# One indirect store instead of sixteen for the pad blocks of a top-2 expert layer

## The chip, the cores and the metric

The kernel runs on one core of one Trainium2 chip. The metric is the device time of one execution in microseconds, the median of three runs. Profiles are of single executions.

## The reference

The input `x` is 128 graphs of 128 nodes with 128 features. A graph layer (layer norm, four scaled self-products chosen by an adjacency number, a sigmoid, a weighted sum of the nodes, a bias) is added to `x`; then a mixture-of-experts layer is added to that:

```python
x = x + _L0_gnn_ref(_layernorm(x), adj, a0, a1, a2, a3, bias)
# _L0_ffn_ref, for all 16384 rows (tokens), 16 experts, the 2 best of them for each token
probs = softmax(einsum('bsd,de->bse', x, gate_w) + gate_b)
top_probs, top_idx = top_k(probs, 2)            # then divided by their sum
hidden = silu(x @ w1[e]) * (x @ w2[e])          # 128 -> 256
out    = sum over the 2 experts of  gate * (hidden @ w3[e])   # 256 -> 128
x = x + _L0_ffn_ref(_layernorm(x), ...)
```

The kernel computes only the two chosen experts of each token.

## The kernel before, in words

`xs` (in the profile `dispatched`) is a DRAM table of rows of 130 float32 words (520 bytes): 128 features, the number of the row of `y` where the result belongs, and the gate. Each of the 16 experts owns a region of CAP = 16384 + 128 rows in it. `y` (in the profile `expert_rows`) takes the gated results, two rows for each token, and behind them rows that nobody reads.

Work goes in two streams that are interleaved in one order, written by hand, `ORDER`, which all five engines walk:

- 32 groups `u` of four graphs each. For every group the graph layer, the norm, the gate, the counting of rows for each expert (`run[:, e]`, the next free row of expert `e`, the same on all partitions), and steps D0 to D3: eight indirect stores from GpSimd (L442), each of 128 rows of `xs`, one row for each partition.
- 271 tiles of 128 rows of `xs`, each of one expert. For tile `c`, in the steps called F, SyncE loads the 128 rows into `xg` (L380), TensorE transposes them (L573), multiplies by `w1` and `w2` (L585), VectorE multiplies (L1017), TensorE transposes that (L577) and multiplies by `w3` (L596), ScalarE applies the gate (L704), and GpSimd stores the rows indirectly into `y` (L457). Eight F steps belong to each group; the load of a tile stands four F steps ahead of its store. A load waits for the store of the tile 16 before it, whose buffer it takes.

Which tiles there are is known only while the kernel runs: complete tiles are listed as they fill. After the last group (u = 31) each expert has a last, partly filled tile. Its free rows must hold something that can be computed and be stored harmlessly: the pad rows. They are zeros with a row number behind the 2 x 16384 real rows of `y`. For this, step PADS of group 31, which stands between the F steps 1 and 2 of the round u' = 34:

- VectorE copies new row numbers into `padx` (a tile of 128 partitions x 16 x 130 words, L1000) and computes `pslot[p, e] = run[e] + p` (L1001);
- GpSimd issues 16 indirect stores (L448 to L451), store `e` writing 128 rows, one for each partition, at `run[e]` and behind it.

SyncE waits for all sixteen before its first tile load of the round u' = 35, tile 232 (L376). That load is followed by the first of the early sums: SyncE loads eight rows of `y` for each partition, 512 KB (L310), between the tile loads, when the stores of tiles 0 to 223 have landed. VectorE adds them to `x`, ScalarE stores the result. 20 of the 32 groups go this way beside the tiles 232 to 270, the other 12 after the last tile.

At the start GpSimd fills constants (L405 to L431) and counts them in the semaphore `s_c`; TensorE waits for all 17 (L467), VectorE's `constants` too (L1027). The pad rows are also stored once, directly, at the start (L350).

Each queue works in order: what stands behind a waiting instruction on its engine waits too.

Of the kernel before, what the change touches and what calls it, by code (L numbers as in the profile page):

```python
# [6 lines left out]
G, P, D = 128, 128, 128  # L7
E, HID = 16, 256
# [28 lines left out]
ALU = mybir.AluOpType  # L37
# [4 lines left out]
U32 = mybir.dt.uint32  # L42
I32 = mybir.dt.int32
X = mybir.AxisListType.X


def build(nc, x, adj, a0, a1, a2, a3, bias, gate_w, gate_b, w12d, w3d, out):
    xs = nc.dram_tensor("dispatched", [XS_ROWS, ROW], F32, kind="Internal").ap()
    y = nc.dram_tensor("expert_rows", [Y_ROWS, D], F32, kind="Internal").ap()

    with ExitStack() as ctx:
        def sb(name, shape, dt=F32):
            return ctx.enter_context(nc.sbuf_tensor(name, shape, dt))
# [4 lines left out]
        def sem(name):  # L58
            return ctx.enter_context(nc.semaphore(name))
# [34 lines left out]
        run = sb("run", [P, E + 1])  # L94
# [6 lines left out]
        padx = sb("padx", [P, E, ROW])  # L101
        padi = sb("padi", [P, E], I32)
        padi2 = sb("padi2", [P, E], I32)
        pslot = sb("pslot", [P, E], U32)

        part = sb("part", [P, E + 1])
        full = [sb(f"full{b}", [P, E + 1]) for b in range(2)]
# [29 lines left out]
        iop = sb("iop", [P, 1])  # L137
# [10 lines left out]
        s_c = sem("pool_constants")  # L148
# [27 lines left out]
        s_so = sem("slot_steps")  # L176
# [5 lines left out]
        s_padi = sem("pad_slots")  # L182
        s_pads = sem("pads_stored")
# [18 lines left out]
        def wait(eng, s, count):  # L202

            if not isinstance(count, int) or count > 0:
                eng.wait_ge(s, count)

        def apart(eng):


            eng.sem_inc(s_apart, 1)  # L210
# [60 lines left out]
        def has(s, c):  # L271

            return not isinstance(s, int) or 0 <= 2 * TPG * s + c < TILES
# [12 lines left out]
        SO = 5  # L286
# [10 lines left out]
        def _(sp):  # L297
# [55 lines left out]
            def body(step, s, b, c):  # L353
                u = s * 2 + b
                if step == "LOAD":
                    if not (isinstance(s, int) and u + 2 >= GROUPS):

                        wait(sp, s_adjb, u + 1)
                        apart(sp)
                        load_adj(u + 2, b)  # L360
                    if not (isinstance(s, int) and u + 3 >= GROUPS):

                        wait(sp, s_x[1 - b], (s + b) * 16 + 16)
                        apart(sp)
                        load_x(u + 3, 1 - b)
                if step == "F" and has(s, c):
                    if (c + TPG * LAG) % TPG == 0:

                        if not (isinstance(s, int) and u - 3 > GROUPS):
                            wait(sp, s_list, u - 3)  # L370
                            apart(sp)
                            wait(sp, s_d0[b], (s - 1) * (GB * 16))
                            apart(sp)
                            wait(sp, s_d1[b], (s - 1) * (GB * 16))
                        if isinstance(s, int) and u == GROUPS + 3:
                            sp.wait_ge(s_pads, 16 * E)  # L376

                    row = sp.value_load(tiles[0:1, 1, bass.ds(tile(s, c), 1)], min_val=0, max_val=XS_ROWS // P - 1)
                    wait(sp, s_y[c % YRING], 16 * lap(s, c - RING, YRING))
                    sp.dma_start(xg[c % RING][:, :], xs[bass.ds(row * P, P), :]).then_inc(s_xg[c % RING], 16)  # L380
                if step == "F" and isinstance(s, int):
                    early_load(tile(s, c))
# [20 lines left out]
        @block.gpsimd  # L403
        def _(pool):
            nc.gpsimd.memset(ident[:, :], 0.0).then_inc(s_c, 1)  # L405
            nc.gpsimd.memset(identb[:, :], 0.0).then_inc(s_c, 1)
            nc.gpsimd.memset(tri[:, :], 1.0).then_inc(s_c, 1)
            nc.gpsimd.memset(ones[:, :], 1.0).then_inc(s_c, 1)
            nc.gpsimd.memset(padx[:, :, :], 0.0).then_inc(s_c, 1)
            nc.gpsimd.memset(bias3[:, :], 0.0).then_inc(s_c, 1)  # L410
            nc.gpsimd.iota(ioe[:, :], pattern=[[1, E]], base=0, channel_multiplier=0,
                           allow_small_or_imprecise_dtypes=True).then_inc(s_c, 1)
            nc.gpsimd.iota(iop[:, :], pattern=[[0, 1]], base=0, channel_multiplier=1,
                           allow_small_or_imprecise_dtypes=True).then_inc(s_c, 1)
            nc.gpsimd.iota(run[:, :], pattern=[[CAP, E + 1]], base=0, channel_multiplier=0,
                           allow_small_or_imprecise_dtypes=True).then_inc(s_c, 1)
            nc.gpsimd.iota(full[1][:, :], pattern=[[CAP // P, E + 1]], base=0, channel_multiplier=0,
                           allow_small_or_imprecise_dtypes=True).then_inc(s_c, 1)
            nc.gpsimd.memset(one17[:, :], 1.0).then_inc(s_c, 1)
            nc.gpsimd.iota(tok[:, :].rearrange("p (u c g) -> p u c g", c=2, g=GB),  # L420
                           pattern=[[2 * P * GB, GROUPS], [1, 2], [2, GB]], base=0, channel_multiplier=2 * GB).then_inc(s_c, 1)
            nc.gpsimd.iota(padi[:, :], pattern=[[P, E]], base=2 * TOKENS, channel_multiplier=1).then_inc(s_c, 1)
            nc.gpsimd.iota(padi2[:, :], pattern=[[P, E]], base=2 * TOKENS + E * P, channel_multiplier=1).then_inc(s_c, 1)
            pool.wait_ge(s_c, 14)
            nc.gpsimd.affine_select(out=ident[:, :], in_=ident[:, :], compare_op=ALU.not_equal, fill=1.0,
                                    base=0, pattern=[[-1, P]], channel_multiplier=1).then_inc(s_c, 1)
            nc.gpsimd.affine_select(out=identb[:, :], in_=identb[:, :], compare_op=ALU.not_equal, fill=1.0,
                                    base=0, pattern=[[-1, P]], channel_multiplier=1).then_inc(s_c, 1)

            nc.gpsimd.affine_select(out=tri[:, :], in_=tri[:, :], compare_op=ALU.is_gt, fill=0.0,  # L430
                                    base=0, pattern=[[1, P]], channel_multiplier=-1).then_inc(s_c, 1)  # L431

            def body(step, s, b, c):
                u = s * 2 + b
                if step in ("D0", "D1", "D2", "D3"):
                    if step == "D0":

                        pool.wait_ge(s_hx, u + 1)
                        pool.wait_ge(s_gate, u + 1)
                        apart(pool)  # L440
                    for n in range(2 * int(step[1]), 2 * int(step[1]) + 2):
                        nc.gpsimd.indirect_dma_start(  # L442
                            out=xs[:, :], out_offset=bass.IndirectOffsetOnAxis(ap=slot[b][:, n:n + 1], axis=0),
                            in_=hx[b][:, n * ROW:(n + 1) * ROW], in_offset=None).then_inc((s_d0 if n < GB else s_d1)[b], 16)
                if step == "PADS" and isinstance(s, int) and u == GROUPS - 1:

                    pool.wait_ge(s_padi, 2)
                    for e in range(E):  # L448
                        nc.gpsimd.indirect_dma_start(  # L449
                            out=xs[:, :], out_offset=bass.IndirectOffsetOnAxis(ap=pslot[:, e:e + 1], axis=0),  # L450
                            in_=padx[:, e, :], in_offset=None).then_inc(s_pads, 16)  # L451
                if step == "F" and has(s, c - DEPTH):

                    o = c - DEPTH
                    wait(pool, s_yo, tile(s, o) + 1)
                    apart(pool)
                    nc.gpsimd.indirect_dma_start(  # L457
                        out=y[:, :],
                        out_offset=bass.IndirectOffsetOnAxis(ap=xg[o % RING][:, D:D + 1].bitcast(U32), axis=0),
                        in_=yo[o % YRING][:, :], in_offset=None).then_inc(s_y[o % YRING], 16)  # L460

            program(pool, body)


        @block.tensor
        def _(pe):
            pe.wait_ge(s_c, 17)  # L467
            pe.wait_ge(s_small, 16 * 7)

            def body(step, s, b, c):  # L470
# [259 lines left out]
        def _(dve):  # L730
            v = nc.vector
# [235 lines left out]
            def body(step, s, b, c):  # L967
                u = s * 2 + b
# [28 lines left out]
                if step == "PADS" and isinstance(s, int) and u == GROUPS - 1:  # L997

                    dve.wait_ge(s_dummy, 16)
                    v.tensor_copy(padx[:, :, D:D + 1].bitcast(U32), padi2[:, :]).then_inc(s_padi, 1)  # L1000
                    v.tensor_scalar(pslot[:, :], run[:, 0:E], iop[:, 0:1], None, ALU.add).then_inc(s_padi, 1)  # L1001
                if step == "MASK":
                    wait(dve, s_adjb, u + 1)
                    wait(dve, s_sel, u * KINDS)
# [16 lines left out]
            def constants():  # L1021
# [2 lines left out]
                v.memset(taili[:, :], 0).then_inc(s_cv, 1)  # L1024
                yield

                dve.wait_ge(s_c, 17)  # L1027
                v.tensor_copy(padx[:, :, D:D + 1].bitcast(U32), padi[:, :]).then_inc(s_pad0, 1)
                yield
                dve.wait_ge(s_small, 16 * 7)  # L1030
# [62 lines left out]
```

## Time and profile before

| | us |
|---|---|
| median of three runs | 831.06 (830.33 to 832.76) |
| the profiled execution, its own time | 824.37 |
| its span, first to last instruction | 822.6 |
| TensorE matmuls busy | 718.4 (87%) |
| VectorE busy | 587.2 (71%) |
| ScalarE busy | 590.2 (72%) |
| GpSimd busy | 546.7 (66%) |
| mean granted TensorE clock | 0.951 |

In what follows PE is TensorE (PEld its weight loads), DVE is VectorE, ACT ScalarE, POOL GpSimd, SP SyncE. "L449" is line 449 of the kernel. An instruction's row gives its start and its duration, and in brackets how long its engine sat idle before it and what ended that. For an indirect store, the duration on POOL is the making of the transfer; "DMA to landing" is the time from its issue until the data has landed and the semaphore is told.

### The profile page before, as it was taken

The numbers are of one execution on the slowest core, as the hardware profiler recorded it, in microseconds if no ns is written. First come the engines' busy times: TensorE is split into PE (matmuls) and PEld (weight loads), VectorE is DVE, ScalarE is ACT, GpSimd is POOL, SyncE is SP. The second block draws the span as 40 slices with busy tenths as digits, with TensorE's granted clock in tenths as the row PEclk, the third lists the DMA queues.
The fourth block names the chain that finished last, engine by engine and source line by source line (L and its number), as shares of the span: only waits on it lengthen the run. The fifth ranks groups of instructions, "written<-read, shape, count | busy, mean of one in ns | idle before, by whom it ended". The sixth has DMA issues, their size and how long they took to land.

```text
span 822.6 us, 24018 instructions
## 1 busy us (share of the span) xinstructions
PE 718.4 (87%) x5035; PEld 564.2 (69%) x5068; DVE 587.2 (71%) x2840; ACT 590.2 (72%) x1426; POOL 546.7 (66%) x564
## 2 busy tenths in 40 slices
PE   5787799999999999999999999999999794199930
PEld 4687777778777777777777777777777463166620
DVE  6688888787878787878787878788877441055636
ACT  3566588888888888888888888888886553067720
POOL 2034557777777777777777777777777777757630
PEclk9899999999999999999999999999999887599975
DMA  8612233333333333333333333333222222399958
GB/s 293 211 47 85 70 105 95 104 99 105 105 103 103 103 103 103 103 103 103 103 103 103 103 103 103 103 106 93 81 75 80 78 79 66 89 295 320 304 183 353
DMA packets 78258, 104.10 MB, mean 127 GB/s; under 512 B 16000, under 2 KB 52864, under 8 KB 77936
## 3 DMA queue, kind: packets, MB, share of 16 engines
q1 hardware_dynamic: 56208, 59.06, 25.7%
q0 software_dynamic: 17376, 35.90, 12.1%
q10 hardware_dynamic: 4608, 8.39, 2.7%
q8 instruction: 26, 0.43, 0.2%
q14 instruction: 40, 0.33, 0.1%
HBM read 57.97 MB, written 45.32 MB: 126 GB/s over the span
## 4 chain that ended last, share of the span: by engine, by line
PE 67%; POOL 9%; issue 8%; DMA 4%; DVE 3%; SPq 0%; ACT 0%; DVEq 0%; POOLq 0%; ACTq 0%
PE bH L585 24%; PE bO L596 12%; PE bE L489 12%; PE bXH L577 6%; POOL expert_rows L457 4%; PE bXH L573 4%; PE bE L501 3%; PE bR L517 3%; POOL dispatched L442 3%; DMA al_h2T<-expert_rows 2%; POOL dispatched L449 2%; PE bE L509 1%; PE bT L477 1%; DMA xg<-dispatched 1%; DMA dispatched<-hx,slot 1%
## 5 line engine op out<-in xcount | busy, mean ns | idle before, releaser
L442 POOL DMA_INDIRECT dispatched<-hx,slot x256 | 249.9, 976 | 139.5 <-issue 86.1
L457 POOL DMA_INDIRECT expert_rows<-yo,xg x271 | 275.9, 1018 | 100.3 <-issue 78.8
L585 PE MATMUL bH<-w,xh 128*128 x542 | 282.0, 602 | 3.0 <-issue 2.3
L596 PEld LDWEIGHTS bO<-w3s,xh 128*128 128x128 f32 x1084 | 162.6, 192 | 139.5 <-issue 137.8
L1017 DVE TENSOR_TENSOR hid<-sl,bH 128x256 f32<-128x256 f32 x271 | 112.1, 414 | 140.8 <-ACT sl L700 128.0
L696 ACT ACTIVATE xh<-bXH 128x384 f32<-128x384 f32 (+1 forms) x274 | 131.9, 482 | 53.6 <-PE bXH L577 44.6
L596 PE MATMUL bO<-w3s,xh 128*128 x1084 | 168.0, 278 | 2.6 <-ACT yo L704 1.5
L700 ACT ACTIVATE sl<-bH 128x256 f32<-128x256 f32 x271 | 103.4, 382 | 69.5 <-PE bH L585 63.9
L489 PE MATMUL bE<-sc,hT 128*128 128x128 f32 x1024 | 139.9, 281 | 1.3 <-ACT sc L624 1.0
L489 PEld LDWEIGHTS bE<-sc,hT 128*128 128x128 f32 x1024 | 127.7, 196 | 3.6 <-ACT sc L624 2.4
L704 ACT ACTIVATE yo<-bO,xg 128x128 f32<-128x128 f32 x271 | 99.5, 367 | 23.2 <-PE bO L596 9.8
L573 PE MATMUL bXH<-ident,xg 128*128 128x128 f32 x271 | 77.9, 287 | 35.8 <-DMA xg<-dispatched 34.4
L577 PE MATMUL bXH<-ident,hid 128*128 128x128 f32 x542 | 104.9, 276 | 0.0
L858 DVE COPY_PREDICATED sel_lk<-mask,bE 128x512 f32<-128x512 uint16 x96 | 70.2, 731 | 38.2 <-PE bE L489 37.7
L585 PEld LDWEIGHTS bH<-w,xh 128*128 128x128 f32 x542 | 82.6, 193 | 6.8 <-issue 6.8
L624 ACT ACTIVATE sc<-bT,acol 128x512 f32<-128x512 f32 x128 | 82.6, 685 | 0.0
L577 PEld LDWEIGHTS bXH<-ident,hid 128*128 128x128 f32 x542 | 67.7, 142 | 1.2
L628 ACT ACTIVATE hx<-xall,nmr,rs 128x128 f32 (+1 forms) x128 | 55.6, 484 | 16.3 <-DVE nmr L792 13.0
L573 PEld LDWEIGHTS bXH<-ident,xg 128*128 128x128 f32 x271 | 40.9, 151 | 38.0 <-issue 34.0
L749 DVE BATCH_NORM_STATS2 st<-xall 128x6 f32 (+1 forms) x256 | 55.3, 275 | 5.0 <-DMA xall<-in_x 4.7
L628 ACT ACTIVATE hN<-xall,nmr,rs 128x128 f32 (+1 forms) x128 | 55.9, 491 | 2.7 <-DVE nmr L792 2.7
L501 PE MATMUL bE<-hN,al_h2T 128*128 128x128 f32 x256 | 35.3, 282 | 12.3 <-ACT al_h2T L676 11.0
(110 smaller groups left out, 883.9 us busy)
## 6 DMA issues: line engine op xcount, KB each, us to landing
xg<-dispatched SPq DMA_DIRECT2D x271, 65.0 KB
xall<-in_x SPq DMA_DIRECT2D x32, 256.0 KB
adji<-in_adj_t SPq DMA_DIRECT2D x32, 256.0 KB
sc<-expert_rows SPq DMA_DIRECT2D x16, 512.0 KB, 5.6
out_x<-xall ACTq DMA_DIRECT2D x32, 256.0 KB
expert_rows<-yo,xg POOLq DMA_INDIRECT x271, 2.2
w<-in_w SPq DMA_DIRECT2D x1, 4096.0 KB, 15.3
dispatched<-hx,slot POOLq DMA_INDIRECT x256, 2.3
```

The lines of the kernel that those rows point to most:

```text
L442: nc.gpsimd.indirect_dma_start(out=xs[:, :], out_offset=bass.IndirectOffsetOnAxis(ap=slot[b][:, n:n + 1], axis=0), in_=hx[b][:, n * ROW:(n ...
L457: nc.gpsimd.indirect_dma_start(out=y[:, :], out_offset=bass.IndirectOffsetOnAxis(ap=xg[o % RING][:, D:D + 1].bitcast(U32), axis=0), in_=yo ...
L489: last = nc.tensor.matmul(bE[:, k % 2, g * P:(g + 1) * P], hT[:, g * P:(g + 1) * P], sc[:, k, g * P:(g + 1) * P], start=True, stop=True)
L573: last = nc.tensor.transpose(bXH[:, 0:P], xg[x_ % RING][:, 0:D], ident[:, :])
L577: last = nc.tensor.transpose(bXH[:, (1 + h) * P:(2 + h) * P], hid[t_ % 2][:, h * P:(h + 1) * P], ident[:, :])
L585: nc.tensor.matmul(bH[h_ % 2][:, :], xh[h_ % 2][:, 0:P], w12[:, bass.ds(e * (2 * HID), 2 * HID)], start=True, stop=True).then_inc(s_hp, 1)
L596: last = nc.tensor.matmul(bO[:, 0:D], xh[(c - 1) % 2][:, (1 + h) * P:(2 + h) * P], w3s[:, bass.ds(e * (2 * D) + h * D, D)], start=(h == 0) ...
L628: return nc.scalar.activation(into, xall[:, bass.ds(u * (GB * D) + g * D, D)], ACT.Identity, bias=nmr[:, n:n + 1], scale=rs[:, n:n + 1])
L696: nc.scalar.activation(xh[c % 2][:, lo:hi], bXH[:, lo:hi], ACT.Copy).then_inc(s_xh, 1)
L700: nc.scalar.activation(sl[h_ % 2][:, :], bH[h_ % 2][:, 0:HID], ACT.Silu).then_inc(s_sl, 1)
L704: nc.scalar.activation(yo[o_ % YRING][:, :], bO[:, 0:D], ACT.Copy, scale=xg[o_ % RING][:, D + 1:D + 2]).then_inc(s_yo, 1)
L1017: v.tensor_tensor(hid[h_ % 2][:, :], sl[h_ % 2][:, :], bH[h_ % 2][:, HID:2 * HID], ALU.mult).then_inc(s_hid, 1)
```

## The change

Where sixteen stores wrote one row for each of 128 indices, one store writes 16 consecutive rows (8320 bytes) for each of 128 indices. Partition `p` serves expert `p // 8`, and within its 128 pad rows the sixteen that begin at `run[p // 8] + 16 * (p % 8)`. All 16 x 130 words of the partition in `padx` go there. The rows written are the same ones; which pad row lands in which place differs.

The index of each partition is computed from two new constants: `pown[p, e]`, 1 where `e = p // 8` and else 0, and `pskip[p, e] = 16 p - 128 e`. VectorE adds `pskip` to `run`, multiplies by `pown`, sums over `e` and casts, four instructions each waiting for the one before, in the place of the one of before. GpSimd makes the constants at the start with one memset, one iota and two affine selects, the last behind a further wait, so that `s_c` counts 21. SyncE waits for 16 counts of `s_pads` instead of 256.

```diff
-        pslot = sb("pslot", [P, E], U32)
+        pslot = sb("pslot", [P, 1], U32)
+        pfirst = sb("pfirst", [P, 1])
+        pown = sb("pown", [P, E])
+        pskip = sb("pskip", [P, E])
+        prun = sb("prun", [P, E])
@@ SyncE, first load of the round after the pads
-                            sp.wait_ge(s_pads, 16 * E)
+                            sp.wait_ge(s_pads, 16)
@@ GpSimd, constants
+            nc.gpsimd.memset(pown[:, :], 1.0).then_inc(s_c, 1)
+            nc.gpsimd.iota(pskip[:, :], pattern=[[-P, E]], base=0, channel_multiplier=E,
+                           allow_small_or_imprecise_dtypes=True).then_inc(s_c, 1)
...
-            pool.wait_ge(s_c, 14)
+            pool.wait_ge(s_c, 16)
...
+            nc.gpsimd.affine_select(out=pown[:, :], in_=pown[:, :], compare_op=ALU.is_ge, fill=0.0,
+                                    base=0, pattern=[[-(P // E), E]], channel_multiplier=1).then_inc(s_c, 1)
+            pool.wait_ge(s_c, 20)
+            nc.gpsimd.affine_select(out=pown[:, :], in_=pown[:, :], compare_op=ALU.is_ge, fill=0.0,
+                                    base=P // E - 1, pattern=[[P // E, E]], channel_multiplier=-1).then_inc(s_c, 1)
@@ GpSimd, PADS
-                    pool.wait_ge(s_padi, 2)
-                    for e in range(E):
-                        nc.gpsimd.indirect_dma_start(
-                            out=xs[:, :], out_offset=bass.IndirectOffsetOnAxis(ap=pslot[:, e:e + 1], axis=0),
-                            in_=padx[:, e, :], in_offset=None).then_inc(s_pads, 16)
+                    pool.wait_ge(s_padi, 5)
+                    nc.gpsimd.indirect_dma_start(
+                        out=xs[:, :], out_offset=bass.IndirectOffsetOnAxis(ap=pslot[:, 0:1], axis=0),
+                        in_=padx[:, :, :].rearrange("p e r -> p (e r)"), in_offset=None).then_inc(s_pads, 16)
@@ TensorE, at its start, and VectorE's constants()
-            pe.wait_ge(s_c, 17)
+            pe.wait_ge(s_c, 21)
@@ VectorE, PADS
-                    v.tensor_scalar(pslot[:, :], run[:, 0:E], iop[:, 0:1], None, ALU.add).then_inc(s_padi, 1)
+                    wait(dve, s_so, u * SO + SO)
+                    v.tensor_tensor(prun[:, :], run[:, 0:E], pskip[:, :], ALU.add).then_inc(s_padi, 1)
+                    dve.wait_ge(s_padi, 2)
+                    v.tensor_tensor(prun[:, :], prun[:, :], pown[:, :], ALU.mult).then_inc(s_padi, 1)
+                    dve.wait_ge(s_padi, 3)
+                    v.tensor_reduce(pfirst[:, :], prun[:, :], X, ALU.add).then_inc(s_padi, 1)
+                    dve.wait_ge(s_padi, 4)
+                    v.tensor_copy(pslot[:, :], pfirst[:, :]).then_inc(s_padi, 1)
```

## Rows read from the trace of the kernel before

**Rows 1.** The page's 40 slices of 20.6 us, busy tenths.

```profile
PE   5787799999999999999999999999999794199930
POOL 2034557777777777777777777777777777757630
```

**Rows 2.** SyncE's waits over the span: total us, times, longest.

```profile
SPq L376 <- DMA dispatched<-padx,pslot: 27.9, 1, 27.9
```

**Rows 3.** Timeline of PE: start, us, instruction, idle before.

```profile
687.59 0.61 PE L596 MATMUL bO<-w3s,xh 128*128 x4
715.00 0.45 PE L573 MATMUL bXH<-ident,xg 128*128 128x128 f32 x1 [26.80 <-DMA xg<-dispatched]
...
719.45 0.30 PE L573 MATMUL bXH<-ident,xg 128*128 128x128 f32 x1 [1.28 <-DMA xg<-dispatched]
```

**Rows 4.** Timeline of SyncE's queue around the restart.

```profile
712.92 0.33 SPq L380 DMA_DIRECT2D xg<-dispatched  x1
715.13 0.34 SPq L310 DMA_DIRECT2D sc<-expert_rows  x1
716.25 1.43 SPq L380 DMA_DIRECT2D xg<-dispatched  x2
```

**Rows 5.** Timeline of POOL, 690 to 713 us.

```profile
690.76 0.97 POOL L449 DMA_INDIRECT dispatched<-padx,pslot  x1 [0.31 <-issue]
692.03 0.96 POOL L449 DMA_INDIRECT dispatched<-padx,pslot  x1 [0.30 <-issue]
...
709.82 0.97 POOL L449 DMA_INDIRECT dispatched<-padx,pslot  x1 [0.30 <-issue]
711.10 0.96 POOL L457 DMA_INDIRECT expert_rows<-yo,xg  x1 [0.30 <-issue]
712.37 0.97 POOL L457 DMA_INDIRECT expert_rows<-yo,xg  x1 [0.30 <-issue]
```

**Rows 6.** Line 449: ns min/median/max, first and last start; landing times.

```profile
L449 POOL DMA_INDIRECT dispatched<-padx,pslot x16: 963/967/970, 690.8 to 709.8; - x16
...
DMA to landing us min/median/max: 2.3/2.4/2.6
```

**Rows 7.** DMA in 690:712 us: packets, MB, share of 16 engines.

```profile
q0 software_dynamic: 553, 1.13, 15.6%
```

**Rows 8.** DMA in 794:822 us: GB/s in 40 slices.

```profile
GB/s 0 94 269 410 410 322 199 275 415 357 225 278 342 392 413 410 418 404 401 421 416 404 357 404 424 392 413 404 421 413 407 413 424 383 386 269 319 6 199 176
```

**Rows 9.** Landing of the 512 KB loads of line 310, 712:722 us.

```profile
DMA to landing us min/median/max: 3.3/3.7/4.0
```

**Rows 10.** The same line, 712:790 us.

```profile
DMA to landing us min/median/max: 3.3/5.2/6.2
```

**Rows 11.** Landing of the 65.0 KB tile loads, tile xg, whole span.

```profile
DMA to landing us min/median/max: 2.2/2.2/5.9
```

**Rows 12.** Line 350, the direct store of all pad rows: landing.

```profile
DMA to landing us min/median/max: 20.5/20.5/20.5
```

**Rows 13.** Timeline of DVE, 670 to 690 us.

```profile
672.27 0.17 DVE L824 TENSOR_TENSOR cp<-cp,step_row 128x16 f32<-128x16 f32 x1
672.48 0.19 DVE L827 TENSOR_REDUCE er<-cp 128x2 f32<-128x32 f32 x1
...
676.93 0.23 DVE L1001 TENSOR_SCALAR pslot<-run,iop 128x16 uint32<-128x16 f32 x1
678.41 0.42 DVE L1017 TENSOR_TENSOR hid<-sl,bH 128x256 f32<-128x256 f32 x1 [1.25 <-ACT sl L700]
```

**Rows 14.** The start of POOL and of PE.

```profile
5.93 0.29 POOL L430 TENSOR_SCALAR_AFFINE_SELECT tri<-tri 128x128 bf16<-128x128 bf16 x1
...
7.14 1.23 PE L530 MATMUL bH<-identb,ones 128*128 128x128 bf16 x10 [7.14 <-DMA gw<-in_gate_w]
9.36 1.12 PE L477 MATMUL bT<-ident,hN 128*128 128x128 f32 x4 [0.99 <-ACT hN L628]
```

**Rows 15.** Windows: length, busy PE to POOL, granted clock, DMA share, GB/s.

```profile
655.20:657.00 1.80, 1.71 (x5) 1.22 (x6) 0.00 (x0) 0.49 (x1) 1.49 (x2) 0.50 0.52 147
...
662.00:663.00 1.00, 1.00 (x4) 0.53 (x3) 0.00 (x0) 0.29 (x1) 0.69 (x2) 0.50 0.29 67
...
717.50:718.00 0.50, 0.50 (x5) 0.48 (x3) 0.00 (x0) 0.38 (x1) 0.50 (x1) 0.74 1.01 399
```

**Rows 16.** Window from the second tile's start to the last tiles.

```profile
719.45:787.00 67.55, 66.32 (x358) 44.99 (x358) 40.55 (x79) 47.77 (x118) 44.03 (x40) 1.00 0.90 292
```

More of the change, by code:

```diff
@@ L1025, in constants @@
                 yield
-                dve.wait_ge(s_c, 17)
+                dve.wait_ge(s_c, 21)
                 v.tensor_copy(padx[:, :, D:D + 1].bitcast(U32), padi[:, :]).then_inc(s_pad0, 1)
```

## The prediction, made before the result was known

> **What bounds the kernel now.** I read the forty slices first. PE is at nine tenths through most of the run and falls to 4 and 1 in slices 34 and 35, while POOL stays at seven tenths [rows 1]: there something else than PE holds the work. The list of SP's waits names it: one wait of 27.9 us at L376, for the pad stores [rows 2]. The timelines give the order of events. PE ends its last product at 688.20 and starts tile 232 at 715.00, idle for 26.80 us until that tile's load lands [rows 3]. The load was issued at 712.92 [rows 4], right behind the landing of the last pad store: that one starts on POOL at 709.82 [rows 5] and lands some 2.4 us later [rows 6], at 712.2. POOL itself doesn't wait anywhere in this stretch: sixteen stores from 690.76 to the next store at 711.10, each 0.97 us and 0.30 us to the next [rows 5]. So in this stretch the end is set by POOL's making of transfers, not by PE and not by data: the DMA engines are busy for 15.6% of it [rows 7].
>
> Behind it, from 719.45 to 787.00, PE is busy 66.32 of 67.55 us at full clock [rows 16]. Nothing there has a time of its own. The early sums begin with tile 232 and with the stores of tiles up to 223, which are also queued on POOL behind the pads. So what PE starts earlier, the end gets.
>
> **The change part by part.**
>
> *POOL.* Fifteen stores go. The pitch is (709.82 - 690.76) / 15 = 1.271 us [rows 5], so the last pad store starts 19.06 us earlier, at 690.76 itself, which is set by the stores ahead of it and doesn't move. In the rows its making takes 963 to 970 ns for 128 indices [rows 6]. The trace has no store with 8320 bytes for an index. From below, the number of indices decides: 0.97 us. From above, each of the 2048 rows is made as now: 16 x 0.967 = 15.5 us, 14.5 more. I take 0 more: the stores of `hx` and of `yo` (520 and 512 bytes for an index) and of the pads all have the same 0.97 us, and what they share is the 128 indices.
>
> *The transfer.* It carries 128 x 8320 = 1,064,960 bytes where the last store of before carried 66,560; of the sixteen, fifteen had landed beneath POOL's work, and that cover goes. In how much more time than 2.4 us does it land? Three rows stand near. A y load of 524,288 bytes lands in 3.3 us at best [rows 9], a tile load of 66,560 in 2.2 [rows 11]: 1.1 us for 457,728 bytes, or 2.40 us for the 998,400 more bytes here. At the 410 GB/s that many slices of the end reach [rows 8], 2.44 us. By what the 17 stores of 690 to 712 cost the engines, 0.156 x 22 / 17 = 0.202 us each [rows 7], fifteen more make 3.03 us. Below nothing it can't come. The upper bounds: the y loads under load land in 5.2 us in the median [rows 10], by the same working (5.2 - 2.2) x 998,400 / 457,728 = 6.5 us more; and the only store of just these bytes landed in 20.5 us [rows 12], behind 6 MB of weights, so 18.1 more. I take 2.4: the DMA engines stand at 15.6% here, as empty as for the first y load, and nothing is issued ahead of it that they still have to do.
>
> By the Trainium skill (DMA: Bandwidth & Descriptors, Anatomy of one DMA) a transfer made on GpSimd takes about 2.0 us and its bytes at 436 GB/s; the estimate from it is 4.44 us against 2.15 for the small one, 2.3 more, where the row for the small ones has 2.4 us in all. The same page's table (Bandwidth, Measured) speaks against it: 6.15 us of engine time for 1 MB and 0.95 for 64 KB, an estimate of 5.2 more, by which the gain would be 2.8 us smaller than mine.
>
> *The restart.* From the last pad store's start to PE's start are 715.00 - 709.82 = 5.18 us [rows 3, 5]. With the slower landing PE starts at 690.76 + 5.18 + 2.4 = 698.3 instead of 715.00: 16.7 us earlier. Two small things then move. SP issues the first y load at 715.13, 2.21 us after the tile load, since it waits for the store of tile 223, started at 712.37 [rows 4, 5]; with POOL free that store starts at 693.30 or so and the y load comes at SP's own pace, about 1.1 us behind the tile load (the pitch between the y load and the next tile load [rows 4]). So tile 233, for which PE was idle 1.28 us [rows 3], can come up to 1.2 us earlier. Against that stands the clock. PE restarts at the lower level in both cases. After the stall at 688 it was back within 717.5 to 718.0, 3 us behind the restart; after an idle of 4.6 us at 655 it was still at 0.50 at 663 [rows 15], and a tile at the lower level takes 1.5 us longer (3.1 instead of 1.63). The sum of both lies between 1.3 us of gain and 1.7 of loss; I take 0.
>
> *DVE.* In place of one instruction there are four in a chain. Steps of this kind follow at 0.21 us (672.27 to 672.48) [rows 13]. The three more cost 0.6 us, so the chain ends near 677.8. Beside it: DVE sits idle for 1.25 us before its next product at 678.41 [rows 13], which hides it; without that cover it would cost 0.6 us. The added wait on the slot steps is for results of 670. POOL comes for the index at 690.76, 13 us later.
>
> *POOL's constants.* Two small fills and two small selects, 0.1 to 0.3 us each, and one wait: the last constant is there 0.8 us later than now, at about 7.0 instead of 6.22. PE's first work waits for another load until 7.14, is only warming, and the first real product waits until 9.36 [rows 14]. Cost 0; if the cover failed, up to 1 us.
>
> **Sum.** 19.06 - 2.4 + 0 + 0 = 16.7 us. The profiled execution would take 824.37 - 16.7 = 807.7. The median of the runs shown is 6.7 us above the profiled time; the saved stall has no reason to scale, so the forecast is 831.06 - 16.7 = 814.4 us.
>
> **The rivals.**
>
> *Making costs by rows.* If POOL makes 2048 pieces as before, only fifteen gaps of 0.304 us go: 4.6 us, less at most 0.2 for the landing: 826.6 us. For it: the bytes and rows are the same. Against: 520 and 512 bytes cost alike. A milder form, some three pieces for an index, costs 1.9 us and gives 816.3.
>
> *Slow landing.* The rows are long, but only eight fall to an engine, and tile stores and loads join the queue. With 6.5 us more for the transfer instead of 2.4 it is 818.5; with 12 us, 824. For it: the loaded y loads [rows 10]; against: the empty engines [rows 7]. (The table of the Trainium skill's page on DMA named above falls here, with an estimate of 817.2.)
>
> *The transfer isn't spread.* This one is slower. If the one store's rows fall to few engines, each at 410 / 16 = 25.6 GB/s [rows 8], one engine needs 41.6 us: 41.6 - 0.2 - 19.06 = 22.3 us slower, 853 us. It decides from about two engines down (1.065 MB / 19.3 us = 55 GB/s). For it: only that nothing like this store is in the trace. Against: the small stores keep about a sixth of all engines' time busy with 66 KB each.
>
> *It doesn't do what it says.* If only the first of the 16 rows moved for each index, the landing term would vanish: 812.0 us.
>
> **How the numbers follow.** Forecast 0.70: with making between 0 and 1.9 us more, transfer 2.2 to 4.0 more, restart -1.3 to +1.7, it alone spans 812.9 to 819.6. Slow landing 0.15, about half of it below 820. Making by rows 0.07. Only one row 0.03. Not spread 0.03. Something unseen of either sign 0.02. The range 811.5 to 820 holds the first, half of the second and the fourth: 0.8. A difference under 0.3% (2.5 us) can't be told from none. All but the slowest landing of 17 us and the unspread store are faster by more: faster 0.94, same 0.02, slower 0.04.
>
> **What would show it.** Right: one row at L449's place starting near 690.8, next store at 692.0; landing 4.8 us behind; SP's wait some 10 to 12 us instead of 27.9; PE idle about 10 us instead of 26.80; the stretch of tiles behind it unchanged in length at 67 to 68 us; DVE's product of 678.41 not later. Making wrong: a POOL row far over 0.97 us. Transfer wrong: landing over 6 us. The forecast as a whole is wrong if PE restarts earlier but the last 100 us grow, by the clock or by the y loads.

## The result and the profile after

The changed kernel takes 809.85 us (median of 4 runs, 805.59 to 811.25) against 830.69 us of the kernel before, timed with it (4 runs, 826.67 to 832.76): ratio 0.9746, 95% interval 0.9693 to 0.9800. That is 20.8 us, where 16.7 were forecast. 809.85 lies below the range, whose lower end was 811.5. The profiled execution took 808.74 us (span 807.0), 15.6 us less than the profiled one of before.

The page of the changed kernel: busy tenths of 40 slices, here of 20.2 us. The hole of two slices [rows 1] has shrunk to one slice of 4.

```profile
span 807.0 us, 24010 instructions
...
PE   5787799999999999999999999999999989499930
...
POOL 2044557777777777777777777777777777566730
```

SyncE's waits: the one of 27.9 us [rows 2] is 11.7.

```profile
SPq L380 <- DMA dispatched<-padx,pslot: 11.7, 1, 11.7
```

The pad store on GpSimd (line 461 now): its making in ns, and its landing in us. The making is that of a row of 128 small indices [rows 6]; only the landing is longer.

```profile
L461 POOL DMA_INDIRECT dispatched<-padx,pslot x1: 962/962/962, 691.7 to 691.7; - x1
...
DMA to landing us min/median/max: 5.1/5.1/5.1
```

The timeline of POOL, start and duration in us: one pad store, and the next store 1.27 us behind it, where there were 20.34 us between first pad store and next store [rows 5].

```profile
691.66 0.96 POOL L461 DMA_INDIRECT dispatched<-padx,pslot  x1 [0.30 <-issue]
692.93 0.97 POOL L469 DMA_INDIRECT expert_rows<-yo,xg  x1 [0.30 <-issue]
694.21 0.96 POOL L469 DMA_INDIRECT expert_rows<-yo,xg  x1 [0.31 <-issue]
```

SyncE's queue and PE at the restart, which answer to [rows 3, 4]. The first y load (L314) follows its tile load by 1.44 us now instead of 2.21, and tile 233 waits 0.22 us for its load instead of 1.28.

```profile
697.66 0.33 SPq L384 DMA_DIRECT2D xg<-dispatched  x1
699.10 0.34 SPq L314 DMA_DIRECT2D sc<-expert_rows  x1
700.22 1.51 SPq L384 DMA_DIRECT2D xg<-dispatched  x2
...
699.56 0.45 PE L585 MATMUL bXH<-ident,xg 128*128 128x128 f32 x1 [10.59 <-DMA xg<-dispatched]
...
703.21 0.45 PE L585 MATMUL bXH<-ident,xg 128*128 128x128 f32 x1 [0.22 <-DMA xg<-dispatched]
...
705.61 0.27 PE L585 MATMUL bXH<-ident,xg 128*128 128x128 f32 x1
```

From PE's restart to the end are 807.0 - 699.56 = 107.4 us, before 822.6 - 715.00 = 107.6. So the two traces differ at one place: the restart. It comes 15.44 us earlier: 19.06 from the fifteen stores, less 7.90 - 5.18 = 2.72 from the way between last pad store and restart, less 0.90 because the pads begin at 691.66 instead of 690.76. That last term lies ahead of everything the change does, and it is the first sign of what went wrong with the forecast. The DMA engines moved 104.10 MB in both traces, so the one store writes all the pad rows.

### The profile page after: what moved, and what is told of

Same layout as the page of the kernel before. It is cut to its first block, busy times and chain, and to the rows that moved or that the text cites. A ratio compares the mean times of both kernels' runs of the same rounds, so it can differ in the third digit from the quotient of the medians.

```text
span 807.0 us, 24010 instructions
## 1 busy us (share of the span) xinstructions
PE 718.1 (89%) x5035; PEld 564.6 (70%) x5068; DVE 587.5 (73%) x2843; ACT 591.2 (73%) x1426; POOL 537.0 (67%) x553
## 2 busy tenths in 40 slices
DMA packets 77890, 104.10 MB, mean 129 GB/s; under 512 B 15760, under 2 KB 52624, under 8 KB 77440
## 4 chain that ended last, share of the span: by engine, by line
PE 64%; issue 8%; DMA 7%; POOL 6%; DVE 6%; SPq 1%; DVEq 1%; ACT 0%; POOLq 0%
PE bH L597 23%; PE bO L608 12%; PE bE L501 11%; PE bXH L589 6%; PE bXH L585 4%; POOL expert_rows L469 3%; PE bR L529 3%; POOL dispatched L455 2%; PE bE L513 2%; DMA xg<-dispatched 2%; DMA dispatched<-hx,slot 2%; DMA al_h2T<-expert_rows 1%; PE bT L489 1%; PE bE L521 1%; DMA sel_lk<-expert_rows 1%
## 5 line engine op out<-in xcount | busy, mean ns | idle before, releaser
L455 POOL DMA_INDIRECT dispatched<-hx,slot x256 | 252.9, 988 | 136.5 <-issue 80.3
```

Of the source, the lines that this page charges most:

```text
L455: nc.gpsimd.indirect_dma_start(out=xs[:, :], out_offset=bass.IndirectOffsetOnAxis(ap=slot[b][:, n:n + 1], axis=0), in_=hx[b][:, n * ROW:(n ...
```

## The experiments

Two theories of the missing 4 us stood at first. A: the change is worth what the traces show, and single executions scatter. B: it is worth more, by a longer stall in ordinary executions or by the shifted start.

**The kernel before, again.** No edit.

> The kernel before, unchanged, for its scatter. Theory A (the change is worth what the two traces show, 15.4 us at PE's restart, and the rest of the measured 20.8 us is scatter of single executions): the ratio is 1 within 0.4%, single executions lie anywhere between 824 and 833 us, and the difference of the medians of this and of the changed kernel, timed again, is nearer to 16 us than to 21. Theory B (unprofiled executions of the kernel before have a longer stall than the profiled one, and the change takes that too): the difference stays at 20 us or more.

12 runs, median 828.49 us (823.58 to 835.10), ratio 1.0014 (0.9986 to 1.0042). Its profiled execution had a span of 832.9 us, 10.3 more than that of before, and shows where these are:

```profile
700.13 0.97 POOL L449 DMA_INDIRECT dispatched<-padx,pslot  x1 [0.30 <-issue]
...
719.22 0.96 POOL L449 DMA_INDIRECT dispatched<-padx,pslot  x1 [0.30 <-issue]
...
724.45 0.45 PE L573 MATMUL bXH<-ident,xg 128*128 128x128 f32 x1 [25.36 <-DMA xg<-dispatched]
```

The pads begin at 700.13 instead of 690.76, 9.4 us later. From there on everything is as before: 24.32 us from first pad store to restart (24.24 before), 108.5 from restart to end (107.6). So the stall isn't longer, and the scatter is made ahead of the pads. Two single executions, 834.65 and 835.10 us, even lie above the 833 that theory A allowed. Two places in this trace make the 9.4 us. PE's first tile starts at 104.95 instead of 101.66, which is 3.3 us, and the 32 groups go at another pace. Here is the start of the graph layer's last product, twelve groups apart, in the trace of before and then in this one:

```profile
303.35 1.05 PE L501 MATMUL bE<-hN,al_h2T 128*128 128x128 f32 x8
...
549.88 1.05 PE L501 MATMUL bE<-hN,al_h2T 128*128 128x128 f32 x8
```

```profile
308.11 1.05 PE L501 MATMUL bE<-hN,al_h2T 128*128 128x128 f32 x8
...
557.30 1.05 PE L501 MATMUL bE<-hN,al_h2T 128*128 128x128 f32 x8
```

246.53 us against 249.19: 41.1 or 41.5 us for a pair of groups. The lag grows from 3.3 us at the first tile to 4.8 and 7.4 at these two places and 9.4 at the pads. The pace doesn't go with the kernel: between 200 and 550 us five of the 14 traces of this study stay at 41.1 us, of kernels with one, two and sixteen pad stores, and nine change over to 41.5 or more for some pairs, of kernels with one to sixteen. In the 12 traces in which the pads stand at their old place they begin between 688.3 and 700.1 us; behind them executions with the same pad stores agree within 1.2 us, as the table near the end shows. What sets the pace of an execution was not found.

**The changed kernel, again, twice.** No edit.

> The changed kernel, unchanged. Theory A (trace right, medians scattered): 16 us faster, ratio 0.981, between 0.978 and 0.984. Theory B (the change takes more than the traces show): ratio 0.975 or less. In its trace one store for the pads of 0.97 us, landing about 5.1 us after its start, and PE idle 10 to 11 us before tile 232.

6 runs, median 810.14 us against 827.07 of 23 runs of before beside them: ratio 0.9811 (0.9776 to 0.9845): 16.9 us by the medians, 15.6 by the ratio. Theory A's numbers. In its trace (span 806.9) the pads land in 4.7 us, and PE restarts 7.44 us behind the pad store. PE is idle for 8.09 us and not for the 10 to 11 expected, since its last product ends later, at 691.28 instead of 688.97.

> The changed kernel once more, beside its two halves on one chip. Theory A: 16 to 17.5 us faster than before, single executions between 805 and 815 us. From its first pad store to the end 115 us, whatever the whole span is, since the scatter is made ahead of the pads.

6 runs, median 812.26 us against 828.58 of 17: ratio 0.9826 (0.9791 to 0.9862). From its first pad store at 694.69 to its end at 809.5 are 114.8 us. 16.3 us by the medians, 14.4 by the ratio: the first lies in theory A's 16 to 17.5, the second below it, and the executions reach to 816.7, above the 815 expected.

**The additions to the start alone**, in the kernel before.

```diff
+            nc.gpsimd.memset(pown[:, :], 1.0).then_inc(s_c, 1)      # and iota pskip, two affine_selects
-            pool.wait_ge(s_c, 14)
+            pool.wait_ge(s_c, 16)
...
-            pe.wait_ge(s_c, 17)
+            pe.wait_ge(s_c, 21)
```

> The kernel before with the changed kernel's additions to GpSimd's constants alone (two fills, two selects, the further wait, counts of 21 for TensorE and VectorE); the sixteen pad stores as before. Theory A (the start is covered; what differs between traces ahead of the pads is scatter of single executions): ratio 1 within 0.4%. Theory B (the shifted start changes how the first 100 us go, as five of the eight traces with the additions have the 32 graph stages begin 2 us earlier and neither of the two without): 2 us faster or more, ratio 0.9975 or less, and its trace has the third group's graph output near 49.3 us instead of 51.6 or later.

829.53 us (12 runs) against 828.58: ratio 1.0008 (0.9983 to 1.0034). The third group's graph output comes at 51.70 us in its trace. Theory B expected 0.9975 or less and falls: that five of eight traces had an early start was chance, or at least isn't due to these instructions.

**The change without the shifted start.** The new constants stand behind all others and have a count of their own, so PE and DVE wait for 17 as before.

```diff
-            pe.wait_ge(s_c, 21)
+            pe.wait_ge(s_c, 17)
...
+                    dve.wait_ge(s_own, 4)
                     v.tensor_tensor(prun[:, :], run[:, 0:E], pskip[:, :], ALU.add).then_inc(s_padi, 1)
```

> The changed kernel with the two new constants behind all the others on a count of their own, so that TensorE and VectorE start at the count of 17 as before; the one wide store as in the changed kernel. Theory A: the same as the changed kernel, 16 to 17.5 us faster than before, ratio 0.979 to 0.981. Theory B (part of the gain is from the start): 14 to 15 us faster, and a trace whose start is that of the kernel before.

810.75 us, ratio 0.9788 (0.9751 to 0.9824): 17.8 us by the medians, 17.6 by the ratio, a little above theory A's 16 to 17.5. Theory B's 14 to 15 us don't come. With the experiment before, this puts the whole gain, as far as the runs resolve it, into the pad store.

**GpSimd kept busy behind the pads.** Fifteen small stores into a table that nobody reads stand behind the wide one; SyncE waits for them only at the end.

```diff
+                    for e in range(E - 1):
+                        nc.gpsimd.indirect_dma_start(
+                            out=scr[:, :], out_offset=bass.IndirectOffsetOnAxis(ap=sidx[:, e:e + 1], axis=0),
+                            in_=padx[:, e, :], in_offset=None).then_inc(s_scr, 16)
```

> The changed kernel with 15 more indirect stores of 128 rows each right behind the one pad store on GpSimd, into a table that nobody reads (1 MB more is stored). It frees the pads' landing but not GpSimd behind it. Theory 1 (GpSimd's making is held by two waits: the pads for tile 232, and the store of tile 223 for the first y load, which stands ahead of tile 233's load on SyncE): tile 232 starts as early as in the changed kernel, but the first y load and tile 233 come some 15 to 17 us later, and the whole is about 17 us slower than the changed kernel, as slow as the kernel before. Rival 2 (only the pads' landing held TensorE): within 2 us of the changed kernel.

829.39 us (12 runs), ratio 1.0017 (0.9985 to 1.0050): the whole gain is gone, though the pads land as early as in the changed kernel, 4.7 us behind their start. Its trace, PE, SyncE's queue and, between them, the store of tile 223 on POOL:

```profile
699.32 0.45 PE L595 MATMUL bXH<-ident,xg 128*128 128x128 f32 x1 [10.33 <-DMA xg<-dispatched]
...
719.62 0.45 PE L595 MATMUL bXH<-ident,xg 128*128 128x128 f32 x1 [16.98 <-DMA xg<-dispatched]
...
696.97 0.33 SPq L388 DMA_DIRECT2D xg<-dispatched  x1
...
713.10 0.97 POOL L479 DMA_INDIRECT expert_rows<-yo,xg  x1 [0.30 <-issue]
...
715.40 0.34 SPq L318 DMA_DIRECT2D sc<-expert_rows  x1
```

Tile 232 runs at once, tile 233 not: on SyncE the first y load stands ahead of its load and waits for the store of tile 223, which stands behind the fifteen and starts at 713.10. Removing the wait for the pads alone gained nothing that these runs show. The change gains because it takes the work from GpSimd, and with it both waits.

**Twice the transfer.**

```diff
+                    nc.gpsimd.indirect_dma_start(
+                        out=scr[:, :], out_offset=bass.IndirectOffsetOnAxis(ap=sidx[:, 0:1], axis=0),
+                        in_=padx[:, :, :].rearrange("p e r -> p (e r)"), in_offset=None).then_inc(s_scr, 16)
                     nc.gpsimd.indirect_dma_start(                      # the pad store
```

> The changed kernel with a second wide store of the same 1,064,960 bytes, into a table that nobody reads, issued right ahead of the pad store. It doubles the transfer and adds one making. Theory 1 (the transfer lies bare on the path at about 400 GB/s, the making takes 1.27 us and overlaps it): pads landing 6.4 us after their start instead of 5.1, in all 2.6 us slower than the changed kernel. Rival 2 (the 2.7 us of later landing are a fixed price of long rows, not bytes): 1.3 us slower. Rival 3 (the two transfers and the makings go one after the other): 3.9 us slower.

814.29 us, ratio 0.9850 (0.9811 to 0.9889). By the medians it is 4.2 us slower than the changed kernel, but the two intervals overlap; the traces are sharper. From the first wide store (688.34) to PE's restart (698.59) are 10.25 us, where the three traces of the changed kernel have 7.90, 7.44 and 7.67, mean 7.67: 2.6 us more, theory 1's number, where rivals 2 and 3 had 1.3 and 3.9. The pads' landing:

```profile
DMA to landing us min/median/max: 6.1/6.1/6.1
```

6.1 us where 6.4 were expected. More bytes land later, and the making of the second store overlaps the transfer of the first.

**Two, four and eight stores.** `N` stores of R = 16 / N rows for each index. VectorE computes N indices instead of one.

```diff
+                    for j in range(N):
+                        nc.gpsimd.indirect_dma_start(
+                            out=xs[:, :], out_offset=bass.IndirectOffsetOnAxis(ap=pslot[:, j:j + 1], axis=0),
+                            in_=padx[:, R * j:R * (j + 1), :].rearrange("p e r -> p (e r)"), in_offset=None).then_inc(s_pads, 16)
```

> The changed kernel with the pads in two stores of eight rows for each index instead of one of sixteen. Theory 1 (making 1.27 us a store, and the bytes of the last store bare): the last store starts 1.27 us later and lands about 3.7 us after its start instead of 5.1: the same time within 0.5 us. Rival 2 (the later landing is a fixed price of long rows): 1.3 us slower, landing 5.1 us still.

> The pads in four stores of four rows for each index. Theory 1 (making 1.27 us a store, transfer of the last store's bytes bare): 3.81 us later start, landing about 3.0 us instead of 5.1, in all 1.7 us slower than the changed kernel. Rival 2 (a fixed price of long rows): 3.8 us slower.

> The pads in eight stores of two rows for each index. Theory 1: 8.9 us later start, landing 2.6 us instead of 5.1, in all 6.4 us slower than the changed kernel, 10 us faster than the one before. A making that grows with rows would show here, in the rows of the pad stores, as shorter ones than in the changed kernel; theory 1 says 0.97 us for all of them.

The pad stores' rows of the three traces: ns of making, and us to landing.

```profile
L462 POOL DMA_INDIRECT dispatched<-padx,pslot x2: 966/966/967, 688.6 to 689.8; - x2
...
DMA to landing us min/median/max: 3.4/3.4/3.5
```

```profile
L462 POOL DMA_INDIRECT dispatched<-padx,pslot x4: 965/969/972, 695.7 to 699.5; - x4
...
DMA to landing us min/median/max: 2.7/2.8/3.0
```

```profile
L462 POOL DMA_INDIRECT dispatched<-padx,pslot x8: 965/965/972, 693.5 to 702.4; - x8
...
DMA to landing us min/median/max: 2.4/2.5/2.8
```

The making is the same for 520, 1040, 2080, 4160 and 8320 bytes an index; the landing goes with the bytes of a store. The landings expected were 3.7, 3.0 and 2.6 us, a little more than those measured. From the first pad store to PE's restart, with the mean of the changed kernel beside it:

| pad stores | first store to restart, us | more than with one | theory 1 | timed, us | ratio |
|---|---|---|---|---|---|
| 1 | 7.67 | | | 810.14 | 0.9811 |
| 2 | 7.66 | 0.0 | 0 | 811.40 | 0.9819 |
| 4 | 9.28 | 1.6 | 1.7 | 813.05 | 0.9796 |
| 8 | 14.33 | 6.7 | 6.4 | 817.41 | 0.9863 |
| 16 | 24.24 | 16.6 | 16.7 | | 1 |

The times (3 rounds, 4 runs each, intervals of 0.5 to 0.6% to either side) can't tell one, two and four apart: the ratio of four is even the lowest. There only the traces decide between the theories, and they do.

**The pad store ahead of the last group's dispatch.**

```diff
-                 ... ("MASK", -1), ("TANH", 0), ("D0", 2),
+                 ... ("MASK", -1), ("TANH", 0), ("PADE", 2), ("D0", 2),      # PADE: the pads' steps of GpSimd and VectorE
```

> The changed kernel with the pad store ahead of the eight dispatch stores of the last group instead of behind them, since its index needs only the counts, which are there some 8 us before GpSimd comes to it. Theory 1 (the pads' landing is the last thing SyncE waits for, 3 us behind the last dispatch store): the transfer is hidden beneath GpSimd's work, the last dispatch store starts 1.27 us later and lands 2.3 us behind its start, PE restarts 2.7 us earlier than in the changed kernel, and the whole is 2 to 3 us faster. Rival 2 (the restart is held by the dispatch stores and GpSimd's queue as a whole, the landing hidden): no change.

The step did what it should: counted from GpSimd's first instruction of the moved stretch, PE restarts at 19.14 us (677.38 to 696.52) instead of 21.89 (677.67 to 699.56), 2.75 us earlier. But from restart to end it takes 109.0 us instead of 107.4, and less than half of the gain is left. In windows of its trace (length, busy PE, PEld, DVE, ACT, POOL, granted clock, DMA share, GB/s) the clock is at 0.50 for eight us behind the restart; in the changed kernel it was at 0.50 for five. That the clock takes the 1.6 us is argued, not shown: over the traces with the pads at their old place and nothing added behind them, the way from restart to end lies between 107.1 and 109.0 us.

```profile
696.50:701.00 4.50, 3.62 (x10) 2.35 (x11) 0.42 (x1) 1.24 (x3) 2.85 (x3) 0.50 0.77 246
701.00:703.50 2.50, 2.50 (x7) 1.47 (x7) 0.00 (x0) 0.56 (x2) 0.97 (x1) 0.50 0.84 232
703.50:704.50 1.00, 1.00 (x7) 1.00 (x7) 0.42 (x1) 0.53 (x2) 0.00 (x0) 0.50 1.01 380
704.50:706.00 1.50, 1.50 (x7) 0.98 (x6) 0.00 (x0) 0.72 (x3) 0.55 (x1) 0.82 0.88 256
```

Timed it is 811.45 us, ratio 0.9802 (0.9751 to 0.9854), not to be told from the changed kernel.

**The last dispatches in one piece.** As above, and the eight stores of the last group one behind the other.

```diff
-                    for n in range(2 * int(step[1]), 2 * int(step[1]) + 2):
+                    final = isinstance(s, int) and u == GROUPS - 1
+                    for n in (range(2 * int(step[1]), 2 * int(step[1]) + 2) if not final else range(2 * GB) if step == "D0" else ()):
```

> As in the kernel called early, the pad store ahead of the last group's dispatch stores, and these eight one behind the other, ahead of the four stores of results that stood between and behind them. Theory 1 (TensorE's restart is set by when GpSimd gets to the last dispatch store, 1.27 us for each store ahead of it): the last dispatch store starts 3.8 us earlier than in early, TensorE restarts some 3.8 us earlier, and the whole is 2 to 4 us faster than early, ratio to before about 0.975. Rival 2 (the results' stores, now 10 us later, hold the tiles' buffers, or the clock eats it): no faster than early.

809.16 us, ratio 0.9789 (0.9756 to 0.9823); the changed kernel beside it 812.26, 0.9826. No gain over it can be shown, nor over the kernel of the experiment before, which ran on another chip. In the trace theory 1's step came: PE restarts 15.44 us behind the pad store (679.76 to 695.20) instead of 19.14, 3.7 us earlier. From there to the end it takes 111.7 us, and the trace shows a wait behind the restart:

```profile
695.20 0.30 PE L586 MATMUL bXH<-ident,xg 128*128 128x128 f32 x1 [2.20 <-DMA xg<-dispatched]
...
696.30 0.97 POOL L470 DMA_INDIRECT expert_rows<-yo,xg  x1 [0.30 <-issue]
...
698.61 0.34 SPq L314 DMA_DIRECT2D sc<-expert_rows  x1
...
703.08 0.44 PE L586 MATMUL bXH<-ident,xg 128*128 128x128 f32 x1 [5.18 <-DMA xg<-dispatched]
```

Tile 232 waits 2.20 us instead of 10.59, and tile 233 5.18 instead of 0.22: the first y load, at 698.61, again waits for the store of tile 223. GpSimd only changed the order of its stores, so this one starts at 696.30, 16.5 us behind the pad store, as in the experiment before (693.90 behind 677.38). It is the second wait of the experiment with fifteen stores, here in a kernel that was meant to be faster. Rival 2's forecast, no faster, fits the time; the wait that the trace shows is not the one on the tiles' buffers that it named.

## Why the prediction missed, step by step

**Making** (one store at 0.97 us, fifteen pitches of 1.271 us): right. 962 ns.

**Landing** (2.4 us more): right. 5.1, 4.7 and 4.8 us in the three traces, 2.3 to 2.7 more than the small store's 2.4. The Trainium skill's fit (DMA: Bandwidth & Descriptors, Anatomy of one DMA) had given an estimate of 2.3 more, and the traces agree. The estimate of 5.2 more, from the same page's table (Bandwidth, Measured), which is of loads, shows in no run here.

**Restart** (the sum of y load and clock taken as 0): right in size. The way from restart to end is 107.4, 107.5 and 107.1 us after, 108.3 with the unshifted start, against 107.6, 108.5 and 108.8 in the three traces with sixteen stores, so in the mean the gain was larger by 0.7 us. In the first two traces tile 233 did come earlier, by 0.8 us, and ran at the lower clock for it: the clock was back 5 us behind the restart instead of 3. DVE's chain ended at 678.63, ahead of its next product at 679.18; the start cost nothing that a run could show.

**The sum** is thus borne out where it can be seen. From the first pad store to the end:

| | us |
|---|---|
| before, two traces | 131.8, 132.8 |
| its start with the additions | 133.0 |
| changed, three traces | 115.3, 115.0, 114.8 |
| the change without the shifted start | 115.9 |

The means are 132.5 and 115.3: 17.3 us, with 16.7 forecast.

**From the sum to the time** (831.06 - 16.7 = 814.4, and the range of 811.5 to 820): this step failed. It took the median of three runs, 831.06, as the place to subtract from, and gave a range whose every term came from the part behind the pads; the scatter of whole executions had no term in it. Over all executions timed for this study the kernel before has the median 828.25 (67 runs, 821.2 to 835.2, standard deviation 3.0) and the changed one 811.1 (16 runs, 805.6 to 816.7, 2.7): 17.2 us apart. The forecast lay 4.5 us above the measured 809.85. Of these, 2.8 are 831.06 lying above the 828.25, 1.3 are the changed kernel's first four runs lying below the 811.1, and 0.4 are the change being worth 17.15 instead of 16.7.

There was a sign of it: the prediction noted that the profiled execution was 6.7 us below the median, and carried this as a constant, when it was a measure of how far two executions of one kernel lie apart. It also took 0.3%, 2.5 us, for what can't be told from none. With a scatter of 3 us for one run, a median of three or four is uncertain by about 2 us, and the difference of two medians by 2 to 2.5 (estimates from the runs above). The lower end of the range should have lain some 3 us lower, near 808. By the same estimate the first 20.8 us lie not quite two such steps above 17.2. Chance can do that, and the repeats (16.9 and 16.3 us, and 16.6 without the eight runs of the result) speak for it; what made just those executions long and short no trace shows.

Of the rivals none happened: making by rows, slow landing, an unspread store and a store of one row are each excluded by the rows of lines 461 and 462, by the bytes moved, the same before and after, and by the second wide store costing 2.6 us.

## What to carry to other kernels

On a queue that is paced by the making of indirect stores, count the stores first and their bytes second: merging them gives back a pitch of 1.27 us for each, less what the last store's longer landing costs. Here two stores of 4160 bytes an index and one of 8320 came out alike, and four cost 1.6 us more. Before a wait is removed, ask which other wait hangs on the same queue; here the y load stood right behind, and a later version walked into it. And when a forecast is taken from two places of one trace, put the scatter of whole executions into the range beside the terms of the sum, above all when the profiled execution and the median already disagree.

## What the runs showed of the hardware

The making of an indirect store of 128 indices took 0.96 to 0.97 us at 520 as at 8320 bytes for an index. 1,064,960 bytes landed 4.7 to 5.1 us behind the start of one such store, 532,480 in 3.4. The middle groups of these kernels go at 41.1 or about 41.6 us for a pair, in one trace for a while at 42.2, and in most executions at both in turn, with no difference in the program. Together with the start this moved the pads by up to 9.4 us between two executions of one kernel, more than most edits to it. The prediction had not reckoned with it, and its cause stays open.
